# Sharing TensorE's eight PSUM banks between an FFN and an attention: four and four in place of five and three

## What was changed

The number of banks in the FFN's ring goes from five to four, and in the attention's ring from three to four. The helpers that give the bank and the wait of a tile or group follow the two constants. Nothing else differs: the order of the slots, the plan of the attention products and the orders of the other engines stay.

```diff
-NFB = 5
-NAB = 3
+NFB = 4
+NAB = 4
```

## The computation

```python
xn = _layernorm(x, axis=-1)                       # x: (8, 2048, 1024) float32
x = x + attn(xn, Wq, bq, Wk, bk, Wv, bv) + ffn(xn, gamma, beta, fc1_q, ..., fc2_bias)

def attn(x, Wq, bq, Wk, bk, Wv, bv):
    q, k, v = x @ Wq + bq, x @ Wk + bk, x @ Wv + bv
    scores = causal(q @ k.T / 32)                 # softmax over the whole score matrix
    e = exp(scores - max(scores))
    return (e / sum(e)) @ v

def ffn(x, ...):                                  # w = (q - 128) * scale per group of 128 rows
    h = layernorm(x) * gamma + beta
    y = silu(h @ dequant(fc1_q) + fc1_bias)       # 1024 -> 4096
    return x + 0.5 * (y @ dequant(fc2_q) + fc2_bias)
```

## The kernel as it stood

| what | value |
|---|---|
| time, median of 3 runs | 2007.57 us (2006.99 to 2137.3) |
| time of the profiled execution | 2021.36 us |
| its span on the slowest core (core 5) | 2019.8 us |
| spans of the eight cores | 1993.2 to 2019.8 us |
| TensorE matmul busy | 1748.3 us (87%) |
| VectorE busy | 1333.3 us (66%) |
| GpSimd busy | 1007.5 us (50%) |
| ScalarE busy | 884.4 us (44%) |
| chain that ended last | TensorE 68%, DMA 12%, VectorE 7% |

### Its profile

One profiled execution on the slowest core, in us unless ns is written; L12 is line 12 of the kernel. 1 busy time (PEld: TensorE's weight loads), 2 busy tenths in 40 slices (PEclk: granted clock), 3 DMA queues, 4 the chain that ended last, 5 costly groups with the idle time before them and its releaser, 6 DMA issues.

```text
span 2019.8 us, 31517 instructions; the slowest of 8 cores (1993.2 to 2019.8 us)
## 1 busy us (share of the span) xinstructions
PE 1748.3 (87%) x8004; PEld 792.2 (39%) x8004; DVE 1333.3 (66%) x1842; ACT 884.4 (44%) x1373; POOL 1007.5 (50%) x817
## 2 busy tenths in 40 slices
PE   6256067878899988899999899999999799999998
PEld 2132023333344443344444344444344344444443
DVE  6247078867886668877677565656666486676665
ACT  2023045545565535344344346677744233333333
POOL 2012036545565536555455436666766446555556
PEclk9667579989999999899999988899999899999999
DMA  6754554434444343221232333333321554322222
GB/s 199 27 127 129 13 149 149 150 123 151 149 160 144 104 150 114 95 66 45 72 108 81 104 114 93 103 100 115 96 80 44 175 175 140 119 89 92 82 89 84
DMA packets 118508, 222.13 MB, mean 110 GB/s; under 512 B 20288, under 2 KB 27456, under 8 KB 118336
## 3 DMA queue, kind: packets, MB, share of 16 engines
q1 hardware_dynamic: 118336, 220.11, 38.1%
HBM read 156.08 MB, written 63.99 MB: 109 GB/s over the span
## 4 chain that ended last, share of the span: by engine, by line
PE 68%; DMA 12%; DVE 7%; issue 6%; ACT 4%; SPq 1%; POOL 1%; DVEq 0%; ACTq 0%; POOLq 0%
PE PB L558 10%; PE PB L549 10%; PE PB L560 10%; PE PB L550 9%; PE PB L650 8%; PE PB L631 8%; PE PB L613 7%; PE PB L600 6%; DMA XT<-xT 4%; DMA hst<-MR 4%; DVE COL L970 2%; DMA Q<-hq 1%; DVE ACQ L923 1%; DMA hR<-XT 1%; ACT YP L724 1%
## 5 line engine op out<-in xcount | busy, mean ns | idle before, releaser
L1170 POOL TENSOR_TENSOR ACC<-ACC,TMP 128x512 f32<-128x512 f32 x496 | 639.2, 1292 | 604.4 <-ACT TMP L742 602.1
L985 DVE SCALAR_TENSOR_TENSOR YP<-PB,CST,YP 128x512 f32<-128x512 f32 x896 | 669.8, 748 | 267.3 <-PE PB L550 143.1
L742 ACT ACTIVATE TMP<-PB,CST 128x512 f32<-128x512 f32 x496 | 339.5, 685 | 666.8 <-PE PB L560 654.4
L549 PE MATMUL PB<-H,Q 128*128 128x512 bf16 x1024 | 399.9, 391 | 112.6 <-DVE YP L985 56.5
L1000 DVE SCALAR_TENSOR_TENSOR ACC<-PB,CST,ACC 128x512 f32<-128x512 f32 x496 | 369.8, 746 | 179.3 <-PE PB L560 168.9
L558 PE MATMUL PB<-Y,Q 128*128 128x512 bf16 x1024 | 398.3, 389 | 75.0 <-DVE YP L985 39.3
L550 PE MATMUL PB<-H,Q 128*128 128x512 bf16 x1024 | 400.5, 391 | 0.0
L560 PE MATMUL PB<-Y,Q 128*128 128x512 bf16 x1024 | 398.7, 389 | 0.0
L613 PE MATMUL PB<-XC,BT 128*128 128x512 bf16 (+3 forms) x960 | 270.0, 356 | 0.0
L650 PE MATMUL PB<-PP,VT 128*128 128x512 bf16 (+2 forms) x960 | 263.6, 348 | 0.0
L631 PE MATMUL PB<-WV,XC 128*128 128x512 bf16 x768 | 260.5, 399 | 0.0
(11 more groups left out here) (90 smaller groups left out, 1368.9 us busy)
## 6 DMA issues: line engine op xcount, KB each, us to landing
Q<-hq SPq DMA_DIRECT2D x192, 256.0 KB, 2.9
QST<-q SPq DMA_DIRECT2D x64, 512.0 KB, 4.7
hq<-Q SPq DMA_DIRECT2D x64, 256.0 KB, 2.1
WST<-wqk SPq DMA_DIRECT2D x16, 512.0 KB, 5.1
XNAT<-x SPq DMA_DIRECT2D x16, 512.0 KB, 5.3
XT<-xT SPq DMA_DIRECT2D x32, 256.0 KB, 4.1
hR<-XT SPq DMA_DIRECT2D x32, 256.0 KB, 2.1
HRR<-hR SPq DMA_DIRECT2D x32, 256.0 KB, 3.7
```

The costliest lines, as they stand in the source:

```text
L549: tensor.matmul(ps[:], wt, H[:, g, 0, :], start=True, stop=False)
L742: scalar.activation(TMP[u % 2][:], PB[ffn_bank(n)][:], AF.Identity, scale=sc).then_inc(a_f2, 1)
L985: vector.scalar_tensor_tensor(YP[K % 2][:], PB[ffn_bank(n)][:], S1[:, k * 8 + g:k * 8 + g + 1], YP[K % 2][:], ALU.mult, ALU.add).then_inc( ...
L1170: gpsimd.tensor_tensor(ACC[:, g, :], ACC[:, g, :], TMP[u % 2][:], ALU.add).then_inc(g_acc, 1)
```

## A guess before measuring

It took TensorE as the bound, idle mainly for unevicted FFN banks. Lengthened old stalls (26 us) plus new stalls (20 us), with 0 removed, made about 46 us or 2.3%: 2053 us, range 2016 to 2100 us.

## On the chip

Slower: a run takes 2.5% more time than it did.

With four FFN banks the kernel takes 2058.86 us against 2008.64 us (medians of four runs each); the ratio is 1.0251, 95% interval 1.0227 to 1.0274. The spans of the cores in the profiled execution are 2035.9 to 2056.0 us, where those of before were 1993.2 to 2019.8 us.

The account below looks back on a forecast made before the run.

Parts of the forecast that it names:

- What bounds the kernel: TensorE, idle mainly where an FFN tile finds its next bank not yet evicted: 82.1 us in 52 stalls with five banks.
- the attention's ring of three costs nothing: Score and value products stand behind no idle time, so a fourth attention bank removes 0 us.
- The slack of four banks: Near 1710 us four banks leave 0.85 us after ScalarE's eviction; a slot is 0.77 us, so prompt evictions still fit.
- The sum: Longer old stalls 26 us plus new stalls 20 us, removed 0: about 46 us or 2.3% slower.
- old waits that lengthen: Each of 52 FFN stalls grows by up to one slot, 40 us in all; taken as 26 us because bursts share it.
- The term of the new waits: FFN evictions ending four to five slots late become 52 new stalls of half a slot each, 20 us.
- The way to no loss: Present stalls come in few bursts, other evictions prompt: a dozen slots lost, about 10 us, time 2018 us.

## Review

### Why the prediction was right, and which of its terms were not

The main cause of the 50 us is the FFN ring's lost bank, and above half of the loss comes from one stage of slots 1024 to 1407, called the value stage here: TensorE forms the attention's values in it and ScalarE the exponentials, and in 20 of its rounds of 16 slots an FFN tile waits for ScalarE. With four FFN banks and the eighth bank left empty the kernel is 1.0257 times the one before (1.0150 to 1.0363), as after the whole change. With the fifth bank given back in slots 1024 to 1407 alone, that stage falls from 348.6 to 321.7 us, its length before the change (medians of the cores).

**What bounds the kernel: right.** The prediction said that TensorE stands still mainly where an FFN tile finds its bank not yet evicted, and that the attention's ring of three costs nothing. After the change the attention's score and output products stand behind no idle time worth naming (0.7 and 0.8 us in the whole span), as before, and leaving their fourth bank out changes nothing that can be measured.

**The slack of four banks: right where it was read.** From one round near 1710 us it took that four banks leave 0.85 us behind ScalarE's eviction. The part from slot 1408 to the end, which holds that round, gets 1.3 us longer than its 513 us. It does not hold where ScalarE changes its activation table twice in a round: there the same eviction is late with five banks already (19 waits of 23.1 us in all on core 3), and each such wait grows by most of a slot, to 36.9 us in 20 waits. With the loads gone (SiLU in the place of the exponential) the stage has none of these waits and takes 295.7 us with four banks and 295.3 us with five.

**The sum: right in total, wrong in its terms.** Predicted were 2053 us within 2016 to 2100 us, measured were 2058.86 us. The prediction took 26 us for old waits that lengthen and 20 us for as many new waits again, 46 us in all. TensorE's waits for FFN banks on core 3 (it ran the value stage at a granted clock of 1.00 before, where core 5, which the page before shows, had 0.81; us in total, times, longest us), first before, then after:

```profile
PE PB L549 <- DVE YP L985: 55.8, 2, 54.4
PE PB L558 <- DVE YP L985: 38.2, 21, 8.0
PE PB L549 <- DVE ACC L1000: 29.7, 15, 2.9
PE PB L558 <- ACT YP L724: 23.7, 22, 2.2
...
PE PB L549 <- DVE ACC L995: 3.5, 3, 1.9
PE PB L549 <- ACT TMP L742: 1.7, 2, 1.2
```

```profile
PE PB L549 <- DVE YP L985: 100.5, 28, 53.1
...
PE PB L549 <- ACT YP L724: 38.9, 24, 2.3
PE PB L558 <- DVE ACC L1000: 33.7, 21, 3.2
...
PE PB L558 <- DVE ACC L995: 4.3, 3, 2.0
PE PB L558 <- ACT TMP L742: 2.0, 3, 1.4
```

Without the one long wait in the start (54.4 and 53.1 us) they went from 98.2 us in 64 waits to 126.3 us in 78: 28.1 us. Matched by the tile whose eviction is awaited, the old waits grew by 20.2 us where 26 were predicted, and the new ones are 18 with 8.9 us where 52 with 20 us were predicted (a few small old ones are gone). The term of the new waits was mis-sized. A count of late evictions misleads even more: in the trace of before on core 3, 199 evictions from slot 16 on end after the start of the tile four slots later, by 195 us in all, nearly seven times what four banks cost in waits. The likely reason, not tested by itself, is that one wait holds back the whole order, and the evictions behind it are then on time.

**The step that was missing: the clock.** On core 3 the span grew by 53.2 us, so 25 us are not waits for FFN banks. Most of these came from products that ran slower, which the sum did not have: TensorE's busy time in the value stage rose by 12.6 us for the same products, with a granted clock of 0.97 instead of 1.00, and a lower clock accounts for about 5 us more in slots 16 to 1023. The other 7 us or so are open (below). The timeline of the stage shows products 0.42 us apart, the pace of 1.2 GHz, behind a wait of 2.10 us. When eight products were put into each of the 20 waits, the stage was 9.9 us shorter with TensorE working more, and its granted clock was 1.00. The Trainium skill has this in "TensorE: Matmul & The Clock Gate", section "A second HAM failure mode: psum-queue depth-cycling": frequent short idle times between groups that cycle through PSUM banks let the clock swing between its two levels. This trace agrees, with 0.97 against 1.00 in the stage. In that stage the lost bank costs 27.0 us on core 3, nearly twice the 14.4 us that TensorE's idle time shows. That the forecast came so close is therefore partly luck: what the new waits did not bring, slower products that it left out made up for.

**The way to no loss: it did not come.** The prediction's strongest counter-case, few bursts and all else prompt at about 10 us, describes the last 640 slots, which lost 1.3 us, but not the kernel.

**What stays open.** Slots 16 to 1023 lose 17.7 us (7.7 + 10.0). On core 3 the part is 23.2 us longer (length, then busy us and count of each engine, granted clock, DMA share, GB/s; before and after):

```profile
274.70:1161.30 886.60, 809.32 (x3752) 366.90 (x3751) 664.59 (x888) 429.00 (x655) 467.19 (x372) 0.96 0.37 118
276.80:1186.60 909.80, 819.46 (x3751) 366.87 (x3750) 665.72 (x887) 430.40 (x655) 468.23 (x372) 0.95 0.36 115
```

Of this 10.1 us are busy time and the rest idle. The granted clock of 0.9596 before and 0.9550 after accounts for (1 - 0.9550) x 909.8 - (1 - 0.9596) x 886.6 = 5.1 us of it, and the other 5 us of busy time are not explained. The waits there are mostly for VectorE, 70.9 us in 37 before and 82.2 us in 46 after. That the ring makes this loss is shown, since with five banks and no table loads the median core takes 353.5 + 533.9 us there and with four 362.6 + 542.2 us. Which of VectorE's instructions are behind the waits was not tried. The 4.6 us up to slot 16 are not explained: with four FFN banks and the eighth bank empty that part took 276.6 us, 1.2 us above before.

### What to carry to other kernels

Price a ring of buffers where the engine that empties it is at its latest, not in a quiet round: here the worst part was a stage in which ScalarE, which also evicts, swaps tables for another task. Read a lost buffer from the waits that exist already, each longer by up to one slot, and look whether products behind the longer waits run at the lower clock; a count of evictions that would be late overstates it. The profile's default core need not be typical: look at the same stretch on all cores before sizing a wait.

### What the runs showed of the hardware that was not expected

The same kind of wait, for an eviction by ScalarE in the value stage, was followed by slow products in one kernel and not in the other: with five banks the waits of the value stage reach 2.2 us and the granted clock of the stage is 1.00, with four they reach 2.3 us, 1.85 us in the mean, and it is 0.97. As the clock is half while it is low, (1 - 0.966) x 348.5 / 0.5 = 23.7 us of the stage passed at the lower level. On core 3 the clock's records put them into seven stretches, each behind a wait of 2.0 to 2.1 us; seven other waits of 2.0 to 2.3 us there were not followed by one. So the length of a wait alone does not tell whether the clock falls.

On core 5, the slowest core of before and the one that its page shows, the value stage took 337.3 us at a granted clock that the windows give as 0.81 from 1200 to 1300 us, with 12 waits of 11.2 us in all instead of 19 of 23.1 us. That is why the waits for ScalarE looked small in the row that the prediction used (14.7 us for the whole span).

Every table load took 1.28 us in the trace, and the exponential began at 1240.23 us, right at the load's end (1238.94 + 1.28 us), as the load had begun 0.02 us after the instruction before it (1238.29 + 0.63 us). The Trainium skill, "ScalarE: Activation LUTs", section "What ACT_TABLE_LOAD costs", gives about 1283 ns for the load, which agrees, and a drain of about 1380 ns beside it, which the rows here do not show; taking a load away gave back 1.31 us of ScalarE's time.
